# Edge mask of a graph attention block: scatter by thirds into three tables, six in flight, tables filled during the layernorm

## The chip, the cores and the metric

The kernel runs on one core of a Trainium2 chip. The metric is the device time of one execution in microseconds (us). The core has five engines that run their own instruction streams and meet at semaphores: TensorE (PE in the profile; PEld is its weight load), VectorE (DVE), ScalarE (ACT), GpSimd (POOL) and SyncE (SP), which here only issues DMAs. Sixteen DMA engines move data between HBM and SBUF.

## The reference

The part that matters is the mask. 12288 edges (src, dst, type) are written one after another into a 384 x 384 matrix that starts at minus infinity; where two edges name the same cell, the later one stays. The diagonal gets the value of the last type where no edge has written it.

```python
w = jax.nn.softplus(edge_type_weights)                 # 4 values
mask = jnp.full((N, N), -jnp.inf, dtype=dtype)         # N = 384
mask = mask.at[src, dst].set(w[edge_type - 1])         # 12288 edges
mask = mask.at[idx, idx].set(jnp.where(jnp.isneginf(diag), w[3], diag))
scores = jnp.einsum('hnd,hmd->hnm', q2, k2) * scale + mask[None]   # 16 heads of 64
attn = jax.nn.softmax(scores, axis=-1)
```

Around it: x (384 x 1024) goes through a layernorm, three projections of 1024 x 1024 (v, q, k), three inner projections, the attention above, an output projection with residual, a second layernorm and a gated FFN of width 512 with two hidden layers.

## The kernel before

Every float32 product is made of three TensorE products of a high and a low half. ScalarE makes the high half of a weight unit (`split_hi`, L455, 128 x 1024), VectorE or GpSimd the low half (`w_lo`, L651, L393, L426), in a ring of four slots that SP refills (L302, L333). Units 0 to 7 are the v projection, 8 to 15 its inner projection, 16 to 31 q and k, 32 to 47 the inner q and k of two heads each, interleaved with the attention.

The mask is made beside the projections. An edge gets a code, src * 384 + dst, and the codes go to HBM and come back broadcast to all partitions in `rows` (L316), in 6 groups of 16 edge tiles. A tile is 128 edges, one in each partition, and there are 96. For each tile VectorE compares its 128 codes with those of the 512 edges from its own start on (L760, `compare`) and counts equal ones that come later; an edge with a later twin is sent to a spare cell. `keep` and `locate` (L767, L773) turn the count into the address `cell`. One unit of VectorE's loop handles three tiles, and 32 units cover all 96, one for each weight unit of TensorE.

GpSimd first makes the 96 values per partition, `evalue` (L397 to L402), after the softplus of the weights; writes the empty table with its diagonal to HBM (L404) and waits for it; and then issues one indirect DMA for each tile (L412), 128 elements of 4 bytes. At most `WINDOW` = 4 are in flight: tile t waits until tile t-4 has landed. This is also why a comparison spans 4 tiles: the scatter of a tile may overtake those of the next three, and what is further away is ordered by the wait.

```python
for t in range(ETILES):
    pool.wait_ge(cells, t + 1)
    if t >= WINDOW:
        pool.wait_ge(scattered[t % WINDOW], 16 * (t // WINDOW))
```

When all have landed, GpSimd reads the table back (L416) and adds a bias row to `xs` (L421, three instructions of 128 x 1024). VectorE waits for the table (`mask_in`) and then adds the mask to the scores of head 0, tile after tile (`mask_scores`, L852). TensorE makes the scores of head 0 (L1125), eight more products, and then the scores of head 1, each of which needs the bank that `mask_scores` of head 0 has read.

## Time and profile before

| | us |
|---|---|
| median of 3 runs | 405.99 (405.01 to 406.28) |
| the profiled execution, its own time | 406.77 |
| its span in the trace | 405.0 |
| TensorE busy | 355.1 |
| VectorE busy | 311.1 |
| ScalarE busy | 207.7 |
| GpSimd busy | 202.7 |

A row of the timeline gives the start in us from the start of the span, the duration, the engine and the program's line, the operation with output and inputs, and in brackets how long the engine had stood idle before and what ended that. POOL spans are rough. The 1.8 us between the span and the run's own time lie outside the trace.

### The profile page before, as it was taken

Reading aid. Unit: us, or ns where it says so; the run is one execution under the profiler, and the core shown is the slowest. Engines: PE = TensorE matmul, PEld = TensorE weight load, DVE = VectorE, ACT = ScalarE, POOL = GpSimd, SP = SyncE. Lnnn points to the kernel's source line nnn. Section 1 sums busy time; section 2 is a strip of 40 time slices with the busy share of each in tenths; the row PEclk is TensorE's granted clock in tenths of the full one; section 3 lists DMA queues with packets and bytes.
Section 4 is the critical chain, followed back from the end, with each engine's and each line's share of the span. In section 5 each row is a group of like instructions: output and inputs, shape, how many; then the busy total and the mean of one; then the engine's idle time right before and its main releaser. Section 6 shows DMA issues by size and latency. Waiting matters only on the chain.

```text
span 405.0 us, 6143 instructions
## 1 busy us (share of the span) xinstructions
PE 355.1 (88%) x1934; PEld 326.4 (81%) x1934; DVE 311.1 (77%) x762; ACT 207.7 (51%) x366; POOL 202.7 (50%) x157
## 2 busy tenths in 40 slices
PE   6599999999999999400699999999988999899896
PEld 6599988899999999400698989989967887599774
DVE  4899999999999995200668878768777697787737
ACT  3574434253333435100477888788776745754540
POOL 2264547777567778776524324424423000799300
PEclk9699999999999999855699999999999999999899
DMA  8874496584765445401113333233146344151004
GB/s 306 277 268 170 111 245 180 150 255 153 239 232 157 122 140 176 110 0 9 52 52 93 109 88 91 84 112 92 64 133 239 124 142 169 53 171 40 0 2 155
DMA packets 18332, 54.31 MB, mean 134 GB/s; under 512 B 5504, under 2 KB 5632, under 8 KB 17536
## 3 DMA queue, kind: packets, MB, share of 16 engines
q1 hardware_dynamic: 14528, 52.47, 40.4%
q0 software_dynamic: 3360, 1.24, 1.5%
q8 instruction: 16, 0.26, 0.3%
q10 hardware_dynamic: 416, 0.25, 0.2%
q14 instruction: 12, 0.10, 0.1%
HBM read 48.53 MB, written 2.26 MB: 125 GB/s over the span
## 4 chain that ended last, share of the span: by engine, by line
PE 59%; DVE 14%; issue 8%; ACT 7%; DMA 6%; POOL 4%; DVEq 1%; ACTq 0%; POOLq 0%
PE bank L1044 26%; PE bank L1058 14%; PE bank L1259 9%; DMA table<-evalue,cell 4%; POOL table L412 4%; PE bank L1148 3%; DVE prob L852 3%; PE bank L1294 3%; PE bank L1125 2%; PE bank L1138 2%; DVE stats L660 1%; ACT q L538 1%; ACT prob L544 1%; DVE k_lo L832 1%; ACT w_hi L455 1%
## 5 line engine op out<-in xcount | busy, mean ns | idle before, releaser
L412 POOL DMA_INDIRECT table<-evalue,cell x96 | 105.5, 1099 | 47.8 <-issue 21.6
L455 ACT ACTIVATE w_hi<-stage 128x1024 fp32r<-128x1024 f32 x56 | 59.1, 1058 | 18.2 <-PE bank L1058 11.6
L760 DVE SCALAR_TENSOR_TENSOR junk<-rows,ecode,later 128x512 bf16<-128x512 f32 (+1 forms) x96 | 66.4, 742 | 0.0
L426 POOL TENSOR_TENSOR w_lo<-stage,w_hi 128x1024 fp32r<-128x1024 f32 x14 | 33.5, 2395 | 64.2 <-ACT w_hi L455 64.2
L1044 PE MATMUL bank<-xt_hi,w_hi 128*128 128x384 f32 x184 | 61.6, 335 | 0.2 <-POOL w_lo L393 0.2
L1044 PE MATMUL bank<-xt_hi,w_lo 128*128 128x384 f32 x184 | 61.5, 334 | 0.0
L1044 PE MATMUL bank<-xt_lo,w_hi 128*128 128x384 f32 x184 | 61.5, 334 | 0.0
L544 ACT ACTIVATE prob<-prob,negmax 128x384 f32<-128x384 f32 x48 | 29.2, 610 | 40.6 <-DVE negmax L852 40.5
L651 DVE TENSOR_TENSOR w_lo<-stage,w_hi 128x1024 fp32r<-128x1024 f32 x39 | 47.8, 1229 | 2.8 <-ACT w_hi L455 2.8
L852 DVE CUSTOM_DVE_ANT_0 prob<-bank,mask 128x384 f32<-128x384 f32 x48 | 24.6, 547 | 28.7 <-DMA mask<-table 28.7
L1044 PE MATMUL bank<-qk_hi,w_lo 128*128 128x384 f32 x128 | 44.0, 344 | 0.0
L1044 PE MATMUL bank<-qk_hi,w_hi 128*128 128x384 f32 x128 | 43.9, 343 | 0.0
L494 ACT ACTIVATE qk_hi<-bank,col 128x384 f32 (+1 forms) x24 | 13.9, 581 | 57.6 <-PE bank L1044 56.1
L1044 PE MATMUL bank<-qk_lo,w_hi 128*128 128x384 f32 x128 | 43.3, 339 | 0.0
L1125 PE MATMUL bank<-k_hi,q 128*128 128x384 f32 x48 | 17.0, 355 | 29.0 <-DVE negmax L852 28.8
L868 DVE TENSOR_TENSOR pt_lo<-bank,pt_hi 128x384 fp32r<-128x384 f32 x48 | 24.4, 549 | 21.0 <-ACT pt_hi L550 21.0
L1044 PEld LDWEIGHTS bank<-xt_hi,w_hi 128*128 128x128 f32 x184 | 34.5, 188 | 0.6 <-POOL w_lo L393 0.5
L1044 PEld LDWEIGHTS bank<-xt_lo,w_hi 128*128 128x128 f32 x184 | 34.5, 188 | 0.0
L1044 PEld LDWEIGHTS bank<-xt_hi,w_lo 128*128 128x128 f32 x184 | 34.5, 188 | 0.0
L1125 PEld LDWEIGHTS bank<-k_hi,q 128*128 128x128 f32 x48 | 9.4, 196 | 29.6 <-issue 29.6
L445 POOL TENSOR_TENSOR w_lo_b<-stage_b,w_hi_b 128x1024 fp32r<-128x1024 f32 x5 | 12.5, 2522 | 26.4 <-DVE xn L696 26.4
L1044 PEld LDWEIGHTS bank<-qk_hi,w_lo 128*128 128x128 f32 x128 | 24.5, 191 | 0.0
(142 smaller groups left out, 856.2 us busy)
## 6 DMA issues: line engine op xcount, KB each, us to landing
stage<-in_weights SPq DMA_DIRECT2D x64, 512.0 KB, 3.6
rows<-codes SPq DMA_DIRECT2D x5, 1216.0 KB, 7.5
stage_b<-in_weights SPq DMA_DIRECT2D x8, 512.0 KB, 5.1
xs<-in_x SPq DMA_DIRECT2D x3, 512.0 KB, 5.1
table<-evalue,cell POOLq DMA_INDIRECT x96
k_hi<-k_hi SPq DMA_DIRECT2D x8, 192.0 KB, 4.3
k_lo<-k_lo SPq DMA_DIRECT2D x8, 192.0 KB, 4.5
out<-yt SPq DMA_DIRECT2D x6, 256.0 KB, 2.0
```

The costliest lines, as they stand in the source:

```text
L412: pool.indirect_dma_start(out=table, out_offset=bass.IndirectOffsetOnAxis(ap=cell[:, t:t + 1], axis=0), in_=evalue[:, t:t + 1], in_offset= ...
L426: pool.tensor_tensor(w_lo[:, slot], stage[:, slot], f32(w_hi[:, slot]), ALU.subtract).then_inc(lo_ready, 1)
L455: nc.scalar.activation(w_hi[:, slot], stage[:, slot], ACT.Copy).then_inc(hi_ready, 1)
L544: nc.scalar.activation(prob[:, hh, s], prob[:, hh, s], ACT.Exp, scale=-1.0, bias=negmax[:, hh, s:s + 1], accum_out=psums[:, hh, s:s + 1]). ...
L651: nc.vector.tensor_tensor(w_lo[:, slot], stage[:, slot], f32(w_hi[:, slot]), ALU.subtract).then_inc(lo_ready, 1)
L760: nc.vector.scalar_tensor_tensor(out=junk[:, d, 0:w], in0=rows[:, g % 2, lo:lo + w], scalar=ecode[:, t:t + 1], in1=later[:, 0:w], op0=ALU. ...
L852: nc.vector.tensor_tensor_reduce(prob[:, hh, s], bank[2 + s][:, 0:NODES], mask8[:, s], -SCALE, 3e38, ALU.add, ALU.min, negmax[:, hh, s:s + ...
L868: nc.vector.tensor_tensor(pt_lo[:, m], bank[PROB_BANKS[hh][m]][:, 0:NODES], f32(pt_hi[:, m]), ALU.subtract).then_inc(pt_l, 1)
L1044: last = nc.tensor.matmul(dst[:, 0:NODES], wp[:, slot, w], ap[:, a0 + k], start=n == 0, stop=n == last_n)
L1058: last = nc.tensor.matmul(dst[:], ap[:, a0 + k, a], wp[:, slot, c], start=k == 0 and m == 0, stop=k == 2 * pairs - 1 and m == 2)
L1125: last = nc.tensor.matmul(bank[2 + s][:, 0:NODES], q2[:, j % 2, h % 2, s * P:(s + 1) * P], k2[:, j % 2, h % 2], start=n == 0, stop=n == 1)
L1259: last = nc.tensor.matmul(dst[:, 0:NODES], hi[:, u % RING, columns(k)], acts[m][:, a0 + k], start=k == 0 and m == 0, stop=k == kt - 1 and ...
```

## The change

The edges are cut into three thirds of 4096, and each third has a table of its own in HBM. Unit u now handles tile u of each third, instead of tiles 3u, 3u+1 and 3u+2. Tiles of different thirds can never meet in a cell of one table, so six scatters fly (`FLYING`) while a table sees two, and a comparison spans 2 tiles (256 codes) instead of 4. The codes come in 8 groups of 4 units, 3 x 640 columns each. The order of the tables is restored at the end: VectorE lays tables 1 and 2 over table 0 where they hold a value.

Beside this:
- The three tables are filled with "absent" by three DMAs issued by GpSimd while the layernorm runs. The diagonal goes into table 0 by a small DMA from ScalarE's queue (3 elements in each partition).
- GpSimd, not VectorE, makes the edges' codes, offsets and a 0/1 map for each type; VectorE, not GpSimd, makes the values (`evalue`) and the low halves of weight units 0, 1 and 2.
- ScalarE's queue takes the DMAs of the codes and of the four type weights, ScalarE splits weight unit 1 ahead of the transposed activations, and its Exp and Ln of the softplus come ahead of unit 2.
- The table read becomes five DMAs under two semaphores, the first two for node tile 0.

```diff
-WINDOW = 4
-GROUP = 16
+TABLES = 3
+THIRD = EDGES // TABLES
+WINDOW = 2
+FLYING = TABLES * WINDOW
+GROUP = 4
...
+            pool.wait_ge(x_sem[2], 16)
+            for t in range(TABLES):
+                pool.dma_start(table_nat[:, t], mask8[:]).then_inc(table_in, 16)
...
-            pool.dma_start(table_nat, mask8[:]).then_inc(table_in, 16)
-            pool.wait_ge(table_in, 16)
+            pool.wait_ge(values, 4)
+            pool.wait_ge(diag_in, 16)
+            pool.wait_ge(table_in, 16 * TABLES)
...
-                pool.wait_ge(cells, t + 1)
-                if t >= WINDOW:
-                    pool.wait_ge(scattered[t % WINDOW], 16 * (t // WINDOW))
+                if t % PER_UNIT == 0:
+                    pool.wait_ge(cells, t + PER_UNIT)
+                if t >= FLYING:
+                    pool.wait_ge(scattered[t % FLYING], 16 * (t // FLYING))
...
-            pool.dma_start(mask8[:], table_nat).then_inc(mask_in, 16)
+            pool.dma_start(mask8[:, 0], table_nat[:, 0, 0]).then_inc(mask_in[0], 16)
+            pool.dma_start(over[:, :, 0], table_nat[:, 1:TABLES, 0]).then_inc(mask_in[0], 16)
+            pool.dma_start(mask8[:, 1:NT], table_nat[:, 0, 1:NT]).then_inc(mask_in[1], 16)
+            for t in range(1, TABLES):
+                pool.dma_start(over[:, t - 1, 1:NT], table_nat[:, t, 1:NT]).then_inc(mask_in[1], 16)
...
+                    act.wait_ge(diag_ready, 1)
+                    act.wait_ge(table_in, 16 * TABLES)
+                        act.dma_start(table_diag, diag3[:]).then_inc(diag_in, 16)
...
+                w = min(WINDOW * P, THIRD - P * u)
...
-                        out=junk[:, d, 0:w], in0=rows[:, g % 2, lo:lo + w], scalar=ecode[:, t:t + 1],
+                        out=junk[:, d, 0:w], in0=rows[:, g % 2, d, lo:lo + w], scalar=ecode[:, t:t + 1],
...
+            def lay_over(s):
+                for t in range(TABLES - 1):
+                    nc.vector.tensor_scalar(present[:, t], over[:, t, s], -0.5 * ABSENT, None, ALU.is_gt).then_inc(found, 1)
+                for t in range(TABLES - 1):
+                    dve.wait_ge(found, (TABLES - 1) * s + t + 1)
+                    if t:
+                        dve.wait_ge(laid, (TABLES - 1) * s + t)
+                    nc.vector.copy_predicated(mask8[:, s], present[:, t], over[:, t, s]).then_inc(laid, 1)
+                dve.wait_ge(laid, (TABLES - 1) * (s + 1))
...
+            dve.wait_ge(mask_in[0], 32)
+            lay_over(0)
+            mask_scores(0, 0, 0)
+            dve.wait_ge(mask_in[1], 16 * TABLES)
+            for s in range(1, NT):
+                lay_over(s)
                 mask_scores(0, 0, s)
```

GpSimd ahead of its first scatter, in the program before (`w_72` are the four type weights after the softplus, `mask_58` is `mask8`):

```order
L393 TENSOR_TENSOR w_lo<-stage,w_hi 128x1024 [waits hi_ready] x3
L397 TENSOR_SCALAR evalue<-place_of,w_72 128x96 [waits w8_ready,e_ready]
L399 TENSOR_SCALAR epart<-place_of,w_72 128x96
L401 TENSOR_TENSOR evalue<-evalue,epart 128x96 [waits values]
L399 TENSOR_SCALAR epart<-place_of,w_72 128x96 [waits values]
L401 TENSOR_TENSOR evalue<-evalue,epart 128x96 [waits values]
L399 TENSOR_SCALAR epart<-place_of,w_72 128x96 [waits values]
L401 TENSOR_TENSOR evalue<-evalue,epart 128x96 [waits values]
L404 DMA table<-mask_58 128x3x384 [waits empty,values]
L412 DMA table<-evalue,cell 147968x1 [waits cells,table_in]
```

And in the changed program:

```order
L412 DMA table<-mask_58 128x3x384 [waits x_sem2]
L412 DMA table<-mask_58 128x3x384 x2
L415 CAST ecol<-ecol_i 128x288 [waits ecol_in]
L417 TENSOR_SCALAR ecode<-ecol 128x96 [waits e_ready]
L418 TENSOR_SCALAR place_of<-ecol 128x96
L419 TENSOR_SCALAR evalue<-ecol 128x96
L420 TENSOR_SCALAR base<-base 128x96
L422 TENSOR_TENSOR ecode<-ecode,ecol 128x96 [waits e_ready]
L423 TENSOR_TENSOR place_of<-place_of,evalue 128x96
L424 TENSOR_TENSOR base<-base,spare 128x96
L426 TENSOR_TENSOR eshift<-ecode,base 128x96 [waits e_ready]
L428 TENSOR_SCALAR is_type<-place_of 128x96 x4
```

The table fill stands first, nothing of 128 x 1024 is left there, and the value arithmetic is gone from GpSimd. The row that follows is the first scatter, `L440 DMA table<-evalue,cell 443136x1`, which waits for `table_in`, `cells`, `diag_in` and `values`.

VectorE between the softplus and its loop, in the changed program:

```order
L774 TENSOR_TENSOR w_lo<-stage,w_hi 128x1024 [waits hi_ready]
L792 SCALAR_TENSOR_TENSOR junk,cnt<-rows,ecode,later 128x256 [waits rows_in0,e_ready,consts]
L792 SCALAR_TENSOR_TENSOR junk,cnt<-rows,ecode,later 128x256 x2
L818 SCALAR_TENSOR_TENSOR w_72<-spx 128x4 [waits sp_act]
L799 SCALAR_TENSOR_TENSOR kept<-cnt,eshift 128x3 [waits cmp_done]
L822 TENSOR_SCALAR w_72<-w_72 128x4 [waits w8_ready]
L805 TENSOR_TENSOR cell<-kept,spare 128x3 [waits kept_ready]
L825 TENSOR_SCALAR diag_76<-ones_75,w_72 128x3 [waits w8_ready]
L826 TENSOR_SCALAR evalue<-is_type,w_72 128x96
L829 SCALAR_TENSOR_TENSOR evalue<-is_type,w_72,evalue 128x96 [waits values] x3
L774 TENSOR_TENSOR w_lo<-stage,w_hi 128x1024 [waits hi_ready]
L809 SCALAR_TENSOR_TENSOR qk_lo<-bank,col,qk_hi 128x384 [waits act_hi,cols_in]
```

The first row is the low half of weight unit 1, the last but one that of unit 2: between them stand the wait for the first group of codes, the values and the diagonal.

VectorE where the mask comes in, in the changed program, from node tile 1 on (before, the `ISA prob,negmax` rows stood alone):

```order
L948 TENSOR_SCALAR present<-over 128x384 [waits mask_in1]
L948 TENSOR_SCALAR present<-over 128x384
L953 COPY_PREDICATED mask_58<-present,over 128x384 [waits found]
L953 COPY_PREDICATED mask_58<-present,over 128x384 [waits laid,found]
L887 ISA prob,negmax<-bank,mask_58 128x384 [waits laid,s_done]
```

Four instructions stand ahead of each of the three additions of the mask.

## Rows read from the trace of the kernel before

**Rows 1.** The page: busy time of each engine, and TensorE's granted clock.

```profile
PE 355.1 (88%) x1934; PEld 326.4 (81%) x1934; DVE 311.1 (77%) x762; ACT 207.7 (51%) x366; POOL 202.7 (50%) x157
...
PEclk9699999999999999855699999999999999999899
```

**Rows 2.** Who waited for whom: us in total, times, longest us.

```profile
PE bank L1125 <- DVE negmax L852: 28.8, 1, 28.8
DVE prob L852 <- DMA mask<-table: 28.7, 1, 28.7
...
POOL table L412 <- DMA table<-evalue,cell: 20.5, 21, 5.4
```

**Rows 3.** The chain that ended last, 186 to 196 us: start, us, what.

```profile
187.75 2.12 DMA table<-evalue,cell
...
190.45 4.41 DMA mask<-table
```

**Rows 4.** Timeline of TensorE around its gap, columns as told above.

```profile
166.63 0.34 PE L1044 MATMUL bank<-qk_lo,w_hi 128*128 128x384 f32 x1
195.78 0.66 PE L1125 MATMUL bank<-k_hi,q 128*128 128x384 f32 x1 [28.82 <-DVE negmax L852]
...
197.84 0.52 PE L1044 MATMUL bank<-qk_hi,w_lo 128*128 128x384 f32 x1
```

**Rows 5.** TensorE by stretches: length, busy (count), granted clock, DMA share, GB/s.

```profile
170.00:172.00 2.00, 0.00 (x0) 0.50 0.04 5
195.00:200.00 5.00, 4.22 (x13) 0.50 0.01 3
```

**Rows 6.** The scatters' line: duration ns min/median/max, first and last start us.

```profile
L412 POOL DMA_INDIRECT table<-evalue,cell x96: 952/961/1873, 40.1 to 187.8; - x96
```

**Rows 7.** Timeline of GpSimd, scatters and the bias additions.

```profile
43.22 0.95 POOL L412 DMA_INDIRECT table<-evalue,cell  x1 [0.30 <-issue]
...
55.11 1.03 POOL L412 DMA_INDIRECT table<-evalue,cell  x1 [5.41 <-DMA table<-evalue,cell]
...
65.64 1.52 POOL L412 DMA_INDIRECT table<-evalue,cell  x1 [0.30 <-issue]
67.46 1.37 POOL L412 DMA_INDIRECT table<-evalue,cell  x1 [0.30 <-issue]
...
97.80 0.95 POOL L412 DMA_INDIRECT table<-evalue,cell  x1 [0.30 <-issue]
...
191.27 6.97 POOL L421 TENSOR_TENSOR xs<-xs,rowvec 128x1024 f32<-128x1024 f32 x3
```

**Rows 8.** Timeline of VectorE beside them.

```profile
65.10 1.22 DVE L651 TENSOR_TENSOR w_lo<-stage,w_hi 128x1024 fp32r<-128x1024 f32 x1
...
67.25 0.75 DVE L760 SCALAR_TENSOR_TENSOR junk<-rows,ecode,later 128x512 bf16<-128x512 f32 x1
...
97.79 0.61 DVE L777 SCALAR_TENSOR_TENSOR qk_lo<-bank,col,qk_hi 128x384 fp32r<-128x384 f32 x1
...
149.23 0.15 DVE L773 TENSOR_TENSOR cell<-kept,spare 128x3 int32<-128x3 f32 x1
...
149.83 0.48 DVE L760 SCALAR_TENSOR_TENSOR junk<-rows,ecode,later 128x256 bf16<-128x256 f32 x1
...
153.39 0.15 DVE L773 TENSOR_TENSOR cell<-kept,spare 128x3 int32<-128x3 f32 x1
...
197.09 1.71 DVE L863 TENSOR_SCALAR prob<-prob,rsums 128x384 f32<-128x384 f32 x2
...
201.14 0.40 DVE L863 TENSOR_SCALAR prob<-prob,rsums 128x384 f32<-128x384 f32 x1
```

**Rows 9.** DMA issues from 14 to 15.5 us: count, KB each, median us to landing.

```profile
rows<-codes SPq DMA_DIRECT2D x2, 1216.0 KB, 7.6
```

**Rows 10.** Timeline in the first layernorm, GpSimd and VectorE.

```profile
10.84 2.34 POOL L393 TENSOR_TENSOR w_lo<-stage,w_hi 128x1024 fp32r<-128x1024 f32 x1 [6.79 <-ACT w_hi L455]
...
10.99 2.21 DVE L685 TENSOR_TENSOR tmp<-tmp,ve 128x1 f32<-128x1 f32 x1
```

More of the change, by code:

```diff
@@ L155, in gnn_ffn @@
         assert at[0] <= nc.sbuf_usable_end, at[0]
+        at[0] = shared + 3 * 4 * NODES * 4
+        over = place("over", [P, TABLES - 1, NT, NODES], F32, 4)
+        at[0] += 2 * NT * NODES * 4
+        present = place("present", [P, TABLES - 1, NODES], I32, 4)
         at[0] = shared + NT * FEAT * 4
@@ L321, in _ @@
             for g in range(8):
-                load_group(g, {2: 2, 4: 3, 5: 4, 6: 5}.get(g), first=g == 0)
+                load_group(g, g if g >= 2 else None, first=g == 0)
             def copy_keys(j, jb):
@@ L478, in layernorm @@
                         deviation(s + 1)
+                    else:
+                        split_hi(1, 1, 1)
             def turned_hi(n):
```

148 lines of the change are left out of this document (80 added, 68 removed).

## The prediction

> **What bounds the kernel now.** I read the page first: TensorE is busy 355.1 of 405.0 us, and its granted clock falls in two places, in the second of the 40 slices (10 to 20 us) and in the slices from 162 to 202 us [rows 1]. A kernel that is 88% busy on one engine has its gain in the gaps, so the next view is who waited for whom. One wait stands out: TensorE waited 28.8 us, once, for VectorE's `negmax`, and VectorE waited 28.7 us, once, for the table to come back from HBM [rows 2]. The chain of waits at that place leads back through the table's read, 4.41 us, to the last scatter, issued at 187.75 us and landed 2.12 us later [rows 3]. TensorE's own timeline shows the price: a product at 166.63, the next at 195.78, 28.82 us idle, and the six score products done at 197.84 [rows 4]. The clock had gone to the half level within the gap, 0.50 from 170 us on, and was still there from 195 to 200 us [rows 5]. So the time is set by the end of the scatters. Call T the moment when the last scatter has landed: 187.75 + 2.12 = 189.87 us. TensorE resumes its projections at 197.84, T + 8.0. All behind that is the same program and moves as a block; all that happens ahead, on TensorE and VectorE, only counts if it moves T or the 8.0 us behind it.
>
> **What sets T.** There are 96 scatters, 952 ns at the least and 961 in the median [rows 6], with 0.30 us between two that nothing holds up. 96 x 0.96 + 95 x 0.30 = 120.7 us. They begin at 40.1 [rows 6] and the last instruction ends at 188.7: 148.6 us. The rest, 27.9 us, has two parts. One is waiting for the scatter four places back: 20.5 us over 21 waits [rows 2], of which 0.30 each would have passed anyway, some 14.5 us. The longest ended at 55.11 (5.41 us): it was for the scatter issued at 43.22, which took over 11 us to land [rows 7]. The other, some 13.4 us, is scatters that took longer than 0.96. Here the two timelines have to be laid beside each other. The scatter of 65.64 took 1.52: VectorE had been at `w_lo` from 65.10 to about 66.2. That of 67.46 took 1.37: VectorE was in a comparison from 67.25 to about 67.9. That of 97.80 took 0.95, with `qk_lo` on VectorE from 97.79 [rows 7, 8]. The first two read both inputs from SBUF, the third reads one from a bank of PSUM. The stretch is what was left of the VectorE instruction when the scatter began.
>
> The cells are not what holds the scatters. The last addresses are ready at 153.39 [rows 8], 34 us before the last scatter.
>
> **The change, step by step.**
>
> *Start of the scatters.* Before, 40.1 us. After, they wait for four things. The tables' fill is issued at 9 to 12 us and nothing later depends on its end before about 20 us. The first cells, the values and the diagonal all come behind the first group of codes. Before, the two groups were issued at 14.6 us and landed 7.6 us later in the median [rows 9]; I take 22.2 us, since the 1.7 MB of fill now share the DMA engines, and the codes go out a little earlier. Three comparisons of 256 columns follow: a row of that width exists, 0.48 us of which 0.41 pass before the next may start [rows 8], so 1.2 us. The softplus' end and the diagonal's values are some seven small instructions, 1.0 us by estimate, the issue 0.5. The diagonal's DMA, 384 elements, is bounded below by a scatter's 2.1 us in a quiet memory [rows 3] and above by the 7.6 us of a load in the busy one [rows 9]. I take 3.6, nearer to the scatter, since it is of that size: 28.5 us. Range 27 to 33.
>
> *Pace.* The 120.7 us stay. At a pace of 1.26 four in flight let a landing take 5.0 us before anybody waits, six 7.6. The 21 waits come to 0.98 us each, so nearly all end within the 2.5 us more; only the one that ended at 55.11 clearly doesn't. I keep 1 us of the 14.5 (bounds 0 and 14.5). The stretch goes the other way: now all 96 scatters fall beside a busy VectorE, not 79, 13.4 x 96/79 = 16.3, while the comparisons shrink (0.75 and 0.48 [rows 8], less 0.07 of overlap each: 0.68 to 0.41), and leave VectorE idle between units, since TensorE sets 4.16 us for a unit (149.23 to 153.39 [rows 8]). I take 13 (bounds 5 and 16.3). Last scatter's end 28.5 + 120.7 + 1 + 13 = 163.2; it began at 162.2 and lands 2.1 to 4.5 us later: T = 165.0. That is 24.9 us earlier. The cells, 153.4 at the latest, stay ahead.
>
> *The front.* Weight unit 0's low half leaves GpSimd. In its 2.34 us VectorE's 128 x 1 product took 2.21, nearly all of it waiting [rows 10], so the layernorm ends some 2 us earlier. Against that, unit 2's low half stands behind the codes on VectorE and may hold TensorE back by 0 to 3 us. Either way it costs or gives nothing at the end: TensorE waits at the gap, and what it gains earlier it waits longer there. The cover goes only if T falls below about 158.
>
> *VectorE's comparisons.* 96 x (0.68 - 0.41) = 26 us less work, all of it beside TensorE's products, worth nothing but the shorter stretches. The eight loads of codes instead of six are 0.98 MB each; each is issued two units, 8 us, ahead of need against the 7.6 us that a larger one took [rows 9], so a small wait of VectorE is possible and hidden while the last scatter (162.2) trails the last cells (153.4) by 9 us.
>
> *Behind T.* This is what the change adds on the path. The read of node tile 0 is two DMAs: 0.6 us to get going as before, 0.8 for one more issue, 4.4 to land [rows 3]: T + 5.8. Then VectorE runs four instructions of 128 x 384 ahead of each of three additions of the mask. The two tests are costed at 0.40 (a scalar operation of that size [rows 8]), the predicated copies at 0.55 (bounds 0.40, and 0.75, the 512-column comparison), with 0.1 for each of three hand-overs: 2.2, and 0.5 for the addition. 3 x 2.7 = 8.1 gives T + 13.9, and two half-clock products with their hand-over 0.8: T + 14.7 if nothing is in the way. The other end: GpSimd adds the bias right behind its five issues, three instructions in 6.97 us [rows 7], which would begin at about T + 4.6 and run into the whole of it. What this does to a VectorE instruction on SBUF stands at 197.09: two scalings took 1.71, where one takes 0.40 [rows 8]. If each bias addition stops one VectorE instruction, that is 5.5 us more: T + 20.2. I take the middle, T + 17.5, against T + 8.0 before: 9.5 us given back.
>
> The Trainium skill (SBUF — State Buffer, "Who interferes with whom") says that a VectorE instruction with two SBUF inputs contends with a GpSimd instruction that reads SBUF, and that the one that comes second is blocked for the other's whole length. It speaks against this change at its tail, and by it the end is T + 20.2, not T + 17.5. The trace agrees with it at 65.64, 67.46 and 197.09 [rows 7, 8].
>
> **The sum.** 24.9 - 9.5 = 15.4 us. The profiled execution took 406.77 (span 405.0), so 391.4 for its like; it lies 0.78 above the median of 405.99, so 390.6.
>
> **The rivals.**
>
> *The scatters keep up with the cells.* TensorE's 4.16 us per unit leave 1.39 for a scatter, and 1.26 is possible. Then T is the last cells, 153.4 less up to 2 for the front, plus the scatters of one unit (3.8) or two (7.6) and a landing of 2.1: 157 to 161. T = 158 gives 175.5, 22.3 us, 383.7. For it: the scatter of 97.80 began beside `qk_lo` and wasn't stretched [rows 7, 8], and units 1 to 7 and 16 to 31 all have one. Against: of 0.39 us to spare in a unit, one stretch of 0.4 or 0.5 takes all.
>
> *Each bias addition stops a lay-over instruction.* T + 20.2: 24.9 - 12.2 = 12.7 us, 393.3; with codes late by 3.5 us, 396.8. For it: 197.09 and 10.99, where VectorE waited for GpSimd's end. Against: the tests follow each other without a wait between them, so they may slip through together.
>
> *The pace stays, and the end is slower.* If what held the scatters was not the four in flight, or six jam the queue as four did, the pace is before's 148.6 us: 28.5 + 148.6 = 177.1, T = 179 to 180, and the tail decides. At T + 17.5 it is 197.5, no change; with the blocked tail T + 20.2 = 200.2, which is 2.4 us slower, 408.4. It decides from T = 180 on. For it: a landing of 11 us, as that of 43.22, stops six in flight too, and more 4-byte writes at a time may make more such. Against: there is one such wait in 96, and 0.98 us is the mean of all.
>
> That the change does not do what it says would show as no scatter ahead of 40 us; nothing in the order of instructions speaks for it.
>
> **Chances.** Forecast, middle tail: 0.50. Keeping up: 0.22. Blocked tail: 0.20. Pace stays: 0.08, of which 0.05 slower and 0.03 without change. A measurement of this kernel tells 0.3%, 1.2 us, from no change. The range takes in T from 157 to 170 with tails of 14.7 to 20.2: 381 to 399 leaves out the pace rival and the last of the others. Faster 0.92, same 0.03, slower 0.05.
>
> **What would show it.** The first scatter's start near 28.5; the scatters' mean duration near 1.09 us with hardly an idle time put down to the landing of another; the last start near 162; TensorE's gap behind the eighth product of unit 35 shrunk from 28.8 to some 15; and VectorE's tests and copies behind the table read longer than 0.4 and 0.55 wherever a bias addition runs. It would be wrong if the diagonal's DMA or the codes hold the start beyond 33, if landings run above 8 us, or if the predicated copy costs far more than 0.75.

## The result, and the profile of the changed kernel

The changed kernel takes 400.48 us in the median of 4 runs (398.41 to 401.16), the one before 405.64 on the same chip. The ratio is 0.9867, with an interval of 0.9836 to 0.9897: faster by 5.2 us. The forecast was 390.6, so the sign is right and two thirds of the gain are missing. 400.48 lies above the range too, by 1.5 us. On a second chip the same kernel stood at 0.9908 [0.9875, 0.9941]. All times and ratios here and below are of executions in the fast state alone; the profiled executions of experiment 5 and of its repeat (402.90 and 401.04 us) are in the slow one, over 1.5% above the fastest of their kernel.

The profiled execution took 400.83 us, its span is 399.1. Its page first: busy time and the granted clock, as in [rows 1].

```profile
PE 357.0 (89%) x1934; PEld 327.9 (82%) x1934; DVE 293.2 (73%) x772; ACT 207.9 (52%) x366; POOL 202.4 (51%) x170
...
PEclk9698999999999999965699999999999999899999
```

VectorE has 18 us less to do and TensorE's work is the same, so the 5 us must come out of a gap. The granted clock still falls there, to 0.6 and 0.5 in the slices from 170 to 200 us. The view of waits shows it, beside [rows 2]:

```profile
PE bank L1176 <- DVE negmax L887: 19.7, 3, 16.8
...
POOL table L440 <- DMA table<-diag: 16.0, 1, 16.0
...
DVE present L948 <- DMA over<-table: 8.9, 1, 8.9
...
POOL table L440 <- DMA table<-evalue,cell: 4.7, 12, 1.4
```

Two rows answer to those of before: TensorE's long wait fell from 28.8 to 16.8 us, and the scatters' waits for landings from 20.5 us over 21 waits to 4.7 over 12. Two are new. GpSimd waits 16.0 us for the diagonal ahead of the first scatter. Behind the last one VectorE waits for the copies of three tables, 8.9 us, and TensorE waits three times for `negmax`, not once.

The chain that ended last, at its start (start, us, what):

```profile
8.91 5.71 DMA codes<-ncode
...
14.64 9.29 DMA rows<-codes
...
24.07 1.30 DVE junk L792 x6
...
26.01 8.25 DMA table<-diag
...
34.29 0.79 issue
35.08 1.12 POOL table L440
```

and at its end, beside [rows 3]:

```profile
170.00 2.48 DMA table<-evalue,cell
...
173.09 0.59 POOL mask L444
173.68 3.99 DMA over<-table
177.69 6.34 DVE present L948 x2
```

The last scatter has landed at 170.00 + 2.48 = 172.48 us. That is T, 17.4 us earlier than before. What lies between T and the next projection is in the timelines of GpSimd, VectorE and TensorE:

```profile
176.56 6.98 POOL L453 TENSOR_TENSOR xs<-xs,rowvec 128x1024 f32<-128x1024 f32 x3
```

```profile
177.69 6.34 DVE L948 TENSOR_SCALAR present<-over 128x384 int32<-128x384 f32 x2 [8.86 <-DMA over<-table]
183.95 1.27 DVE L953 COPY_PREDICATED mask<-present,over 128x384 f32<-128x384 int32 x2
185.43 0.56 DVE L887 CUSTOM_DVE_ANT_0 prob<-bank,mask 128x384 f32<-128x384 f32 x1 [0.22 <-DVE mask L953]
...
185.92 0.62 DVE L948 TENSOR_SCALAR present<-over 128x384 int32<-128x384 f32 x2
```

```profile
186.14 0.66 PE L1176 MATMUL bank<-k_hi,q 128*128 128x384 f32 x1 [16.77 <-DVE negmax L887]
...
191.91 0.52 PE L1095 MATMUL bank<-qk_hi,w_lo 128*128 128x384 f32 x1
```

The same two tests (L948) take 6.34 us at 177.69 and 0.62 us at 185.92. What differs beside them is what GpSimd does: its three bias additions run from 176.56 to 183.54, and the tests end with them, at 184.0. TensorE resumes at 191.91, T + 19.4, where before it was T + 8.0. So 17.4 us were won at T and 11.5 given back behind it, which is the 5.9 us between the two profiled executions.

One more row, the scatters' line, beside [rows 6] (duration ns min/median/max, first and last start in us):

```profile
L440 POOL DMA_INDIRECT table<-evalue,cell x96: 954/1027/2010, 35.1 to 170.0; - x96
```

I call the time from first to last start the stretch: it is 134.9 us, where it was 147.6.

### The profile page after: what moved, and what is told of

Same layout as the page of the kernel before. It is cut to its first block, busy times and chain, and to the rows that moved or that the text cites. A ratio compares the mean times of both kernels' runs of the same rounds, so it can differ in the third digit from the quotient of the medians.

```text
span 399.1 us, 6111 instructions
## 1 busy us (share of the span) xinstructions
PE 357.0 (89%) x1934; PEld 327.9 (82%) x1934; DVE 293.2 (73%) x772; ACT 207.9 (52%) x366; POOL 202.4 (51%) x170
## 4 chain that ended last, share of the span: by engine, by line
PE 27%; DMA 19%; DVE 18%; POOL 15%; issue 13%; ACT 6%; DVEq 1%; ACTq 0%; POOLq 0%
POOL table L440 15%; DMA table<-evalue,cell 12%; PE bank L1310 8%; PE bank L1109 6%; DVE prob L887 4%; PE bank L1199 3%; PE bank L1095 3%; PE bank L1345 3%; DMA rows<-codes 2%; DMA table<-diag 2%; PE bank L1176 2%; PE bank L1189 2%; DVE present L948 2%; ACT prob L583 2%; ACT q L577 1%
## 5 line engine op out<-in xcount | busy, mean ns | idle before, releaser
L440 POOL DMA_INDIRECT table<-evalue,cell x96 | 105.8, 1102 | 46.1 <-issue 25.3
L583 ACT ACTIVATE prob<-prob,negmax 128x384 f32<-128x384 f32 x48 | 29.2, 610 | 31.1 <-DVE negmax L887 30.9
L792 DVE SCALAR_TENSOR_TENSOR junk<-rows,ecode,later 128x256 bf16<-128x256 f32 (+1 forms) x96 | 41.4, 481 | 4.5 <-DMA rows<-codes 4.5
L1095 PEld LDWEIGHTS bank<-xt_hi,w_lo 128*128 128x128 f32 x184 | 35.1, 191 | 0.0
L809 DVE SCALAR_TENSOR_TENSOR qk_lo<-bank,col,qk_hi 128x384 fp32r<-128x384 f32 x24 | 14.8, 617 | 21.9 <-ACT qk_hi L534 21.9
L1176 PEld LDWEIGHTS bank<-k_hi,q 128*128 128x128 f32 x48 | 9.3, 194 | 21.6 <-issue 17.5
```

The source lines that it names most:

```text
L440: pool.indirect_dma_start(out=table, out_offset=bass.IndirectOffsetOnAxis(ap=cell[:, t:t + 1], axis=0), in_=evalue[:, t:t + 1], in_offset= ...
L583: nc.scalar.activation(prob[:, hh, s], prob[:, hh, s], ACT.Exp, scale=-1.0, bias=negmax[:, hh, s:s + 1], accum_out=psums[:, hh, s:s + 1]). ...
L792: nc.vector.scalar_tensor_tensor(out=junk[:, d, 0:w], in0=rows[:, g % 2, d, lo:lo + w], scalar=ecode[:, t:t + 1], in1=later[:, 0:w], op0=A ...
L1095: last = nc.tensor.matmul(dst[:, 0:NODES], wp[:, slot, w], ap[:, a0 + k], start=n == 0, stop=n == last_n)
L1176: last = nc.tensor.matmul(bank[2 + s][:, 0:NODES], q2[:, j % 2, h % 2, s * P:(s + 1) * P], k2[:, j % 2, h % 2], start=n == 0, stop=n == 1)
```

## The experiments

Every kernel is the changed one with one edit, unless said otherwise. The kernel before has medians from 405.3 to 407.8 us on the chips used, so I compare ratios to the kernel before, measured on the same chip: the changed kernel itself is 0.9867 and 0.9908. Experiments 1 to 4 ran on one chip, 5 to 8 on another, the repeats with 9 and 10 on a third, 11 to 14 on a fourth. In the traces one mark is easier to read than T: the start of the first mask read, which GpSimd issues as soon as T is reached (173.09 in the changed kernel, 190.45 before). I call the time from there to TensorE's next projection the tail: 7.4 us before, 18.8 in the changed kernel. Marks come from one execution of each kernel. In seven traces of kernels that are the same up to the first scatter, that scatter starts between 33.4 and 35.6 us, so a shift of 1 us in one trace shows nothing by itself.

**1. Without the diagonal.** The DMA of the diagonal and the wait for it are left out (the table lacks these values).

```diff
-            pool.wait_ge(diag_in, 16)
...
-                    act.wait_ge(diag_ready, 1)
-                    act.wait_ge(table_in, 16 * TABLES)
...
-                        act.dma_start(table_diag, diag3[:]).then_inc(diag_in, 16)
```

> The DMA of the diagonal and the wait for it are left out, so cells of the diagonal that no edge names stay absent. Theory A (the start of the scatters is set by that DMA, 8.25 us from issue to landing, and the pace does not depend on the start): the first scatter starts at about 27.4 us, when the values are ready, instead of 35.1; the last at 162.5 instead of 170.0, and the time falls by 7.7 us to about 392.8. Theory B (the scatters would have caught up anyway, since VectorE's cells or the landings pace them): the last scatter starts after 167 and the time falls by less than 3 us.

398.17 us, 0.9795 [0.9724, 0.9866]. The first scatter starts at 27.95 instead of 35.08, and the last at 166.30 instead of 170.00: half of what the start gives is lost again. The timeline of GpSimd shows one place:

```profile
27.95 1.83 POOL L439 DMA_INDIRECT table<-evalue,cell  x1 [8.78 <-DVE evalue L825]
30.08 1.23 POOL L439 DMA_INDIRECT table<-evalue,cell  x1 [0.30 <-issue]
31.62 0.99 POOL L439 DMA_INDIRECT table<-evalue,cell  x1 [0.30 <-issue]
34.63 0.96 POOL L439 DMA_INDIRECT table<-evalue,cell  x1 [2.02 <-DVE cell L801]
```

The fourth scatter needs the second unit's cells and waited 2.0 us for them, to 34.63. Three scatters at 1.26 us fill 3.8, so a start ahead of 30.8 buys nothing as long as the cells come then.

**2. Bias additions later.** GpSimd starts them when the first head's mask additions are done.

```diff
+                pool.wait_ge(masked, NT)
                 pool.wait_ge(normed, 2 * s + 2) if s < 2 else pool.wait_ge(normed_2, 2)
```

> GpSimd's three bias additions wait until the mask has been added to the three node tiles of head 0. Theory A (the first two tests of the lay-over took 6.34 us only because the bias additions held the shared SBUF interface): both tests take about 0.7 us together, the tail from the last landing to TensorE's first product behind the scores falls from 19.4 to about 13.8 us, and the time falls by 5.5 us to about 395. Theory B (the tests wait for their data, or the copies are what costs): the tail stays above 18 us and the time does not change.

401.3 us, 0.9886 [0.9852, 0.992]: no change against the changed kernel, but not for want of effect. The tests took 0.63 us and the tail fell from 18.8 to 14.25 us. Then the additions held something else. GpSimd and VectorE, right behind:

```profile
184.15 7.27 POOL L454 TENSOR_TENSOR xs<-xs,rowvec 128x1024 f32<-128x1024 f32 x3 [10.05 <-issue]
```

```profile
184.12 5.06 DVE L899 TENSOR_SCALAR prob<-prob,rsums 128x384 f32<-128x384 f32 x2
189.09 0.54 DVE L888 CUSTOM_DVE_ANT_0 prob<-bank,mask 128x384 f32<-128x384 f32 x1
```

Two scalings that take 0.75 us in the changed kernel took 5.06, and head 1's mask additions came that much later. The block had moved, not gone.

**3. Four scatters in flight.**

```diff
-                if t >= FLYING:
-                    pool.wait_ge(scattered[t % FLYING], 16 * (t // FLYING))
+                if t >= 4:
+                    pool.wait_ge(scattered[(t - 4) % FLYING], 16 * ((t - 4) // FLYING + 1))
```

> Each scatter waits for the one four places back instead of six; all else as changed. Theory A (two more in flight took away most of the 20.5 us of waits for a landing): the stretch from the first scatter's start to the last's grows from 134.9 us to about 143 to 147, and the time grows by 8 to 12 us to 409 to 412, slower than before. Theory B (six in flight brought nothing, the shorter comparisons set the pace): no change, 400 to 401.

417.15 us, 1.0296 [1.0239, 1.0352], slower than the kernel before. In its views of waits and of the scatters' line:

```profile
POOL table L440 <- DMA table<-evalue,cell: 24.1, 20, 4.1
```

```profile
L440 POOL DMA_INDIRECT table<-evalue,cell x96: 952/959/2007, 33.7 to 184.2; - x96
```

The stretch is 150.5 us. So six in flight are worth 15.6 us of stretch against the changed kernel (16.5 against experiment 2 on the same chip), more than the 8 to 12 us expected, and without them the change would have lost.

**4. The four-tile comparison back.** The window, and with it the columns of a comparison, from 256 to 512.

```diff
-GROUP_COLS = (GROUP + WINDOW - 1) * P
+WIDE = 4
+GROUP_COLS = (GROUP + WIDE - 1) * P
-                w = min(WINDOW * P, THIRD - P * u)
+                w = min(WIDE * P, THIRD - P * u)
```

> The comparison spans four tiles (512 codes, 7 tiles of codes loaded for 4) instead of two; the cells it drops are ones that the order of the tables would settle anyway. Theory A (a scatter that begins while VectorE reads two SBUF inputs waits for that instruction's end): the mean scatter grows from 1.10 us to about 1.13 to 1.16, the last starts 2 to 5 us later, and the time grows by 2 to 5 us to 402.5 to 405.5. Theory B (the comparison's width does not matter to GpSimd): the mean stays at 1.10 and the time within 1 us of 400.5.

404.82 us, 0.9989 [0.9965, 1.0013]. The stretch is 138.7 us, 3.8 more, and by the ratios the two-tile comparison is worth 3.3 to 4.9 us. Only a part of it is what I had expected, scatters held by the wider comparison: they are busy for 107.0 us where the changed kernel has 105.8, and of the rest 1.8 us are waits for cells that come later. The split isn't firm, since the changed kernel's repeat is busy for 104.6 and experiment 2 for 101.8.

**5. Bias additions on VectorE,** ahead of its wait for the mask.

```diff
-            pool.wait_ge(bo_in, 16)
...
-                pool.tensor_tensor(xs[:, s], xs[:, s], rowvec[:], ALU.add).then_inc(xbo, 1)
...
+            dve.wait_ge(bo_in, 16)
+            for s in range(NT):
+                dve.wait_ge(normed, 2 * s + 2) if s < 2 else dve.wait_ge(normed_2, 2)
+                nc.vector.tensor_tensor(xs[:, s], xs[:, s], rowvec[:], ALU.add).then_inc(xbo, 1)
             dve.wait_ge(mask_in[0], 32)
```

> The changed kernel with its three bias additions taken from GpSimd and put on VectorE just ahead of the wait for the mask, where VectorE idles 8.86 us in the changed kernel's trace (168.8 to 177.69). An operation of their kind and size (two float32 inputs, 128x1024) takes 1.21 us on VectorE in that trace (L774), so the three end near 172.5, before the mask is there. Theory A (the additions on GpSimd hold VectorE's two tests for 6.34 us, and nothing else waits there): both tests come as the mask reads land, at about 0.62 us, TensorE resumes near 14.0 us behind the last landing instead of 19.4, and nothing is blocked behind it, so the gain is 5 to 6 us: 395.0. Theory B (what held the tests are the two mask reads or the DMA writes of the tables, not GpSimd's additions): the tests stay at 6 us and the time within 1 us of 400.5. Theory C (the block is a symptom, the real end is the second mask read, which lands later): gain 2 to 3 us, 398.

398.4 us from two executions, 0.9767 [0.9708, 0.9827]; all four lie 6 us apart. The tail was 14.3 us as theory A has it, but the stretch 142.2 instead of 134.9. I measured it again, beside the unedited changed kernel:

> The changed kernel with the three bias additions on VectorE in its wait for the mask, once more and in more rounds, since four executions lay 6 us apart. Theory A (the additions were what held the tests; the long scatter stretch of the profiled execution, 142 us, was chance): tail near 14.5 instead of 19.4 us, scatter stretch 134 to 139 us, and 4 to 5 us less than the unedited changed kernel beside it, 0.975 of the kernel before. Theory B (VectorE or GpSimd is slowed by the edit in the scatter loop too): stretch 142 us again and within 1.5 us of the unedited one.

397.2 us, 0.9807 [0.9764, 0.985], 4.1 us less than the unedited kernel beside it. Its timelines of GpSimd and VectorE:

```profile
169.18 4.34 POOL L440 DMA_INDIRECT table<-evalue,cell  x1 [0.30 <-issue]
173.81 0.96 POOL L440 DMA_INDIRECT table<-evalue,cell  x1 [0.30 <-issue]
```

```profile
169.19 3.48 DVE L954 TENSOR_TENSOR xs<-xs,rowvec 128x1024 f32<-128x1024 f32 x3
```

A scatter that started 0.01 us ahead of the additions took 4.34 us instead of 0.96: it waited for all three. This scatter of 4.33 or 4.34 is in the traces of both executions, and in those of 7 and 10 below, which have the same edit. The stretch without it is 134.8 us here. In the first one it is 138.9, and the 3.9 us more have no cause that I can show, but they are not the edit's: all four traces from that chip (5 to 8) have 137.0 to 139.5 us without the held scatter, where kernels with the same loop and diagonal have 133.7 to 136.8 elsewhere, and the kernel before is slowest there too, at 407.8. The tail is 15.6 us here, as VectorE waits 2.56 us for the second mask read.

> The changed kernel itself, unedited, on the chip of the three others of this group, so that they can be compared with it and not through the kernel before alone. It was 400.48 us and 0.987 of the kernel before; single executions of it and of its variants lie some 4 us apart. All theories: 0.985 to 0.989 of the kernel before. What its trace adds: whether the first and last scatter (35.1 and 170.0) and the tail (19.4 us) are the same in another execution.

The unedited kernel: 401.67 us, 0.9908, with a start of 35.35, a stretch of 136.2 and a tail of 18.8. The miss is no accident of one execution.

**6. Edge weights first.** VectorE makes `w8`, the diagonal's values, `evalue` and the third unit's low part ahead of the first comparison.

```diff
-            compare(0)
             dve.wait_ge(sp_act, 2)
...
             first_split_lo(2)
+            compare(0)
+            keep(0)
+            locate(0)
```

> The changed kernel with VectorE's operations on the edge weights (w8, the diagonal's column, the four that make evalue, and the third unit's low part) put ahead of the first comparison, into its 3.69 us wait for the rows of codes. The diagonal's DMA can then be issued near 22.5 instead of 26.0. Theory A (the start of the scatters is set by the diagonal's DMA, whose 8.25 us from issue to landing are its own): the first scatter starts at 31 to 32 instead of 35.1, cells of the second unit are there by then, the last one starts 3 to 3.5 us earlier, and the time falls by 3.5 us to 397.0; TensorE's 2.6 us wait for the third unit's low part goes too, which is worth nothing, since TensorE idles 16.8 us before the scores. Theory B (the DMA is slow because it stands in the same traffic as the rows and the weights, and lands when that has drained): landing near 34 as before, time within 1 us of 400.5.

401.96 us, 0.9856 [0.982, 0.9893]: no change. The timelines of ScalarE and GpSimd:

```profile
21.53 0.38 ACTq L543 DMA_DIRECT2D table<-diag  x1
```

```profile
34.33 1.12 POOL L440 DMA_INDIRECT table<-evalue,cell  x1 [15.35 <-DMA table<-diag]
```

Issued 4.5 us earlier, the diagonal let the first scatter go only 0.75 us earlier: it took 12.0 us to land. The cells and TensorE were some 5 us earlier in this kernel, and TensorE waited 22.7 us at its gap for it, not 16.8.

**7. Both of these,** the edits of 5 and 6.

> Both edits, the bias additions on VectorE in its wait for the mask, and the edge weights ahead of the first comparison. One moves the start of the chain of scatters, the other shortens what is behind its end, and nothing between them is shared: if both theories A hold the gains add, 3.5 and 5.5 us, to 391.5. If TensorE or VectorE becomes the bound in between (comparisons that fall behind the scatters), less than the sum: 393 to 395.

400.74 us, 0.9811 [0.9773, 0.9849], start 35.2: nothing beyond what the additions alone give. The diagonal went out at 21.4 and took 13.0 us.

**8. Second group of rows later,** behind two weight loads.

```diff
             load_rows(0)
-            load_rows(1)
...
+                    if uu == 1 and first:
+                        load_rows(1)
```

> The changed kernel with the second group of rows of codes (960 KB) loaded behind two of the weight loads instead of at once behind the first group. In the changed kernel both groups, weights and 1.7 MB of table fill are in flight between 9.5 and 25 us. Theory A (the first group's 9.3 us and the diagonal's 8.25 us from issue to landing are long because of this traffic): the first group lands 1 to 2 us earlier, the diagonal's DMA too takes 2 or more us less, the scatters start near 32, and the time falls by 2 to 3 us, to 398. Theory B (each transfer's time is its own, and the queue in order): start at 34.5 to 35.1, time within 1 us of 400.5.

401.04 us, 0.9819 [0.9782, 0.9856], an interval that overlaps that of the changed kernel. The first rows came no sooner (9.34 us to landing), but the diagonal did:

```profile
27.53 0.38 ACTq L544 DMA_DIRECT2D table<-diag  x1
```

```profile
32.52 1.32 POOL L441 DMA_INDIRECT table<-evalue,cell  x1 [14.75 <-DMA table<-diag]
```

Issued 1.5 us later than in the changed kernel, it let the scatters go 2.6 us earlier: it landed after 4.2 us, not 8.25. The gain didn't reach the end: the stretch is 138.9 us, and TensorE resumes at 194.1, later than in the changed kernel.

The diagonal in all traces, these and those below (us):

```
second rows       kernels              issued            landed
behind the first  7 and 6              21.4 and 21.5     34.4 and 33.5
behind the first  changed, 10 others   25.9 to 27.8      32.6 to 34.9
later             12, 13 and 8         22.0, 24.0, 27.5  31.1, 31.9, 31.7
```

The moment of landing hardly moves with the issue, and it moves with the second rows. How busy the DMA engines are in its flight doesn't tell its length: their share is 0.80 in the changed kernel (26.0 to 34.3) and 0.64 here (27.5 to 31.7), but in experiment 4 they are full (27.0 to 32.7) and it takes 5.8 us. Which transfer it stands behind is not shown.

**9. Table fill behind the edge arithmetic.**

```diff
-            pool.wait_ge(x_sem[2], 16)
-            for t in range(TABLES):
-                pool.dma_start(table_nat[:, t], mask8[:]).then_inc(table_in, 16)
...
                 pool.tensor_scalar(is_type[:, n], place_of[:], float(n), None, ALU.is_equal).then_inc(e_ready, 1)
+            for t in range(TABLES):
+                pool.dma_start(table_nat[:, t], mask8[:]).then_inc(table_in, 16)
```

> The changed kernel with the three table fills (1.7 MB) issued behind GpSimd's arithmetic on the edges, at 16.6 to 19, instead of at 9.5. In the changed kernel's trace the DMA engines move 400 to 430 GB/s without a gap from 9 to 19.5 us, then less. Theory A (the fill, that the change put there, takes its share of full DMA engines from the x, weight and rows transfers: 1.7 MB at 420 GB/s is 4 us): the rows land 1.5 us earlier, near 22.3, the diagonal can be issued near 24.3 and lands by 31, the scatters start 2.5 to 4 us earlier, and the time is 2 to 4 us less than the unedited one's. Theory B (the fill is hidden, or only trades places: landing later it keeps the diagonal's DMA back instead): start at 33.5 or later, within 1.5 us of the unedited one.

402.31 us, 0.992 [0.9891, 0.9949]: nothing. The fill moved less than I meant it to, from 9.5 to 12.7 us, since GpSimd no longer waited for x. The comparison began at 24.6, the scatters at 35.7. Whether the fill slows the first rows stays open.

**10. Additions on VectorE and the later fill.**

> Both: bias additions on VectorE in its wait for the mask, fills behind the edge arithmetic. If the additions held the tail (4.5 us) and the fill the start (2 to 4 us), they add, since one is ahead of the chain of scatters and the other behind: 6.5 to 8 us less than the unedited one, 0.97 of the kernel before. If the fill only trades places: 4.5 us less, the same as with the bias additions alone. If the end of TensorE's projections or the pace of the comparisons takes over the bound: the scatters wait for cells, and the sum is less than the parts.

399.08 us, 0.9817 [0.9777, 0.9856], as with the additions alone. Here it was the very last scatter that started beside the additions (171.53, 4.34 us), and the mask reads were issued 3.4 us later for it.

**11. Bias additions in front.** VectorE makes them in its 3.7 us wait for the first rows, when GpSimd does nothing. The bias is loaded ahead of the third weight tile, and GpSimd's additions are gone as in 5.

```diff
+                if u == 2:
+                    sp.dma_start(rowvec[:], bo.partition_broadcast(P)).then_inc(bo_in, 16)
                 sp.dma_start(stage[:, u], weights[u]).then_inc(w_in[u], 16)
...
-            sp.dma_start(rowvec[:], bo.partition_broadcast(P)).then_inc(bo_in, 16)
...
             first_split_lo(1)
+            dve.wait_ge(bo_in, 16)
+            for s in range(NT):
+                nc.vector.tensor_tensor(xs[:, s], xs[:, s], rowvec[:], ALU.add).then_inc(xbo, 1)
```

> The changed kernel with the three bias additions on VectorE in its 3.7 us wait for the first rows of codes (20.4 to 24.1, where GpSimd does nothing), and the bias loaded ahead of the third weight tile so that it is there. Theory A (GpSimd's additions hold VectorE's tests behind the last scatter, and VectorE's additions hold GpSimd's scatter starts ahead of it; where neither runs, nothing is held): tests 0.62 us each, tail 14.0 to 14.5 us instead of 19.4, scatter stretch 134 to 137 us with 104 to 106 us busy, and 4.5 to 5.5 us less than the changed kernel: 0.975 to 0.978 of the kernel before. Theory B (the tail is the second mask read's landing, and the two engines do not hold each other): tail 17 or more, within 2 us of the changed kernel. Theory C (the earlier bias load delays the weights or the rows by its 1.2 us): start near 36.5, gain 3 to 4 us.

396.9 us, 0.9757 [0.9705, 0.9809]. The timeline of VectorE:

```profile
20.34 3.50 DVE L782 TENSOR_TENSOR xs<-xs,rowvec 128x1024 f32<-128x1024 f32 x3
...
178.01 0.63 DVE L948 TENSOR_SCALAR present<-over 128x384 int32<-128x384 f32 x2 [8.35 <-DMA over<-table]
...
181.91 0.63 DVE L948 TENSOR_SCALAR present<-over 128x384 int32<-128x384 f32 x2 [1.30 <-DMA over<-table]
```

Stretch 135.2, tail 14.5, and no scatter or test held by an addition. The second read is the next limit: VectorE waits 1.30 us for it.

**12. The start.** Edge weights first as in 6, second rows later as in 8, and the second unit's cells ahead of that unit's weight split.

```diff
                 compare(n)
+                if n == 1:
+                    keep(n)
+                    locate(n)
                 split_ahead(n // RING, n % RING)
-                keep(n)
-                locate(n)
+                if n > 1:
+                    keep(n)
+                    locate(n)
```

> The changed kernel with three edits at the start: edge weights ahead of the first comparison, the second group of rows behind the second weight load, and the second unit's cells made ahead of that unit's weight split instead of behind it. Theory A (the diagonal lands late because of the second rows on the DMA engines, and the second cells are late because the weight split ahead of them waits for the same traffic): first scatter at 29 to 31 instead of 35.1, no wait for the second cells, last scatter 4 to 5 us earlier at an unchanged stretch of 135 us, and 4 us less than the changed kernel: 0.977 to 0.980. Theory B (the DMA engines are full to 34 us in any order, or the stretch gives back what the start gains because the comparisons pace it): start 33 or later, or start near 30 with a stretch of 139, and within 1.5 us of the changed kernel.

397.87 us, 0.9781 [0.9731, 0.9832]. Start 31.9, stretch 135.9, last start 167.84, 2.2 us ahead of the first profile of the changed kernel and 3.7 ahead of the second. The second unit's cells were there at 31.0. By the ratios the three edits give 3.5 to 5.2 us against the changed kernel. The first alone has 0.4 to 2.1 and the second 1.9 to 3.6, as much when added, and the third was not tried alone, so it isn't shown that they need each other.

**13. Additions in front and the start.**

> All edits of the two kernels before it in this group. Theory A of both: the tail's 5 us and the start's 4 us add, less about 1 us since the additions now stand ahead of the edge weights on VectorE (diagonal issued near 24 instead of 21.5): 8 us less than the changed kernel, 0.967 to 0.972 of the kernel before, near 392.5. If the start's gain is not there, the same as with the additions alone.

394.41 us, 0.9721 [0.9673, 0.977], the best of all. GpSimd's and TensorE's rows:

```profile
32.76 1.29 POOL L442 DMA_INDIRECT table<-evalue,cell  x1 [13.90 <-DMA table<-diag]
...
166.43 0.96 POOL L442 DMA_INDIRECT table<-evalue,cell  x1 [0.30 <-issue]
```

```profile
183.67 0.52 PE L1099 MATMUL bank<-qk_hi,w_lo 128*128 128x384 f32 x1
```

Start 32.8, stretch 133.7, tail 14.5. Against the changed kernel TensorE resumes 8.2 us earlier, where 11 and 12 alone have 4.0 and 2.5; by the ratios, 1.5 to 1.9% are left of the 2.0 to 2.8% that the two have alone. The additions push the diagonal's issue from 21.97 to 23.99, and the start with it.

**14. Additions behind the last landing.** As 5, with VectorE waiting for all scatters first.

```diff
             dve.wait_ge(bo_in, 16)
+            for landed in scattered:
+                dve.wait_ge(landed, 16 * (ETILES // FLYING))
```

> The changed kernel with the bias additions on VectorE behind the landing of the last scatter instead of ahead of it: 3.5 us in the 5.8 us in which GpSimd issues the mask reads and they land. Theory A (VectorE's additions hold GpSimd's scatter starts, and with them behind the last scatter the stretch is 134 to 137 us with 104 to 106 us busy): if GpSimd's plain DMA issues are not held, tail 14.5 us and 4.5 us less than the changed kernel; if they are held too, the first read lands up to 3.5 us later, tail 17 to 18, 1.5 to 2.5 us less. Theory B (the 3.5 us more in the stretch of the earlier kernels were chance): stretch again 138 or more.

396.3 us, 0.9763 [0.9701, 0.9825]. Stretch 133.9 and tail 13.8: where the additions cannot meet a scatter, the scatter of 4.34 us is gone. They began at 170.52 beside GpSimd's issues of the plain reads from 170.91 on, whose rows have their usual 0.59 and 0.76 us: those are not held.

The table gathers the marks (us). "Additions" says where the bias additions ran.

```
kernel                additions         start  last start  stretch  first read  TensorE resumes  tail
before                GpSimd, behind     40.1    187.8      147.6     190.5         197.8         7.4
changed               GpSimd, behind     35.1    170.0      134.9     173.1         191.9        18.8
changed, again        GpSimd, behind     35.4    171.6      136.2     174.3         193.1        18.8
1 no diagonal         GpSimd, behind     28.0    166.3      138.4     170.8         189.6        18.8
2 later               GpSimd, heads      33.4    167.4      134.0     170.6         184.9        14.3
3 four in flight      GpSimd, behind     33.7    184.2      150.5     186.9         205.7        18.8
4 wide comparison     GpSimd, behind     33.5    172.2      138.7     175.0         193.8        18.8
5 on VectorE          VectorE, scatters  34.7    176.9      142.2     179.6         193.9        14.3
5 again               VectorE, scatters  35.6    173.8      138.2     176.6         192.1        15.6
6 weights first       GpSimd, behind     34.3    171.3      137.0     174.1         192.9        18.8
7 5 and 6             VectorE, scatters  35.2    178.1      142.9     180.8         194.9        14.1
8 second rows later   GpSimd, behind     32.5    171.4      138.9     175.3         194.1        18.8
9 fill later          GpSimd, behind     35.7    171.4      135.7     174.2         193.1        18.8
10 5 and 9            VectorE, scatters  34.7    171.5      136.8     177.6         192.2        14.6
11 front              VectorE, front     34.4    169.6      135.2     173.4         187.9        14.5
12 start              GpSimd, behind     31.9    167.8      135.9     170.6         189.4        18.8
13 both               VectorE, front     32.8    166.4      133.7     169.2         183.7        14.5
14 behind             VectorE, behind    33.5    167.5      133.9     170.9         184.8        13.8
```

## Why the prediction was wrong, step by step

Forecast and trace, by its own terms, against the profiled 400.83 (forecast 391.4 for its like):

*Start of the scatters*: 28.5 taken, range 27 to 33, measured 35.1 (33.4 to 35.6 in the seven traces with this front). This is the step that failed, and with 6.6 of 9.4 us most of the miss. Inside it the diagonal's landing was the term mis-sized: 3.6 us "nearer to the scatter, since it is of that size", measured 8.25 (6.6 to 8.3 in those seven). The upper bound of 7.6 stood in the text and was the better value. By the table behind experiment 8 its size was the wrong thing to look at: it landed at 32.6 to 34.9 whether it was issued at 21.4 or at 27.8, and at 31.1 to 31.9 with 960 KB of rows moved out of its way. The rows landed at 23.9 instead of 22.2, 1.7 us. From the landing of the diagonal to the first scatter another 0.8 passed, which the sum left out; the work between rows and issue was 0.6 less than taken.

That start is also not worth its whole length, which the forecast didn't see. By experiment 1, 7.1 us at the start gave 3.7 at the last scatter, since the second unit's cells were not ready.

*Pace*: 133.7 us forecast between first and last start, 134.9 measured, and by its terms too it was nearly right. Landings cost 4.7 us over 12 waits, of which 3.6 would have passed anyway as issue: 1.1 where 1 was taken. Scatters longer than 0.96 us come to 13.6 (105.8 busy, less 92.2) where 13 were taken. What each of the two edits is worth was too low: six in flight 15.6 us of stretch (experiment 3) where 13.5 were counted, the narrow comparison 3.8 (experiment 4) where 3.3 were. The last landing took 2.48 us from its issue, 0.3 less than taken. So T came at 172.5, beyond the 157 to 170 that the range takes in, and by the start alone.

*The front and the comparisons' 26 us*: costed at nothing beside the shorter stretches, and that holds. TensorE was 2.4 us later at its gap (169.04 and 166.63) and then waited 16.8 us there; in experiment 6 it was earlier and waited 22.7.

*Behind T*: T + 17.5 taken as a middle between 14.7 and 20.2, measured T + 19.4, 1.9 us of the miss. There was no middle: the held end is what the changed kernel has, and kernels 2, 11, 13 and 14 the free one. With a mask read 0.6 us behind T, their 13.8 to 14.5 are T + 14.4 to 15.1 against the 14.7 worked out. That this fits so well is partly luck. The tests, copies and addition of a node tile take 2.5 us where 2.7 were taken, and a wait for the second mask read, 0.7 to 1.3 us, is not in the sum. At the held end it is luck too: the forecast let each of three additions stop one instruction, 5.5 us in all, and what came was one hold of 5.7. The doubt that the two tests "may slip through together" fell the other way: together they waited for all three additions. The copies take 0.64 each, not 0.55.

The Trainium skill (SBUF — State Buffer, "Who interferes with whom") had been weighed there: of a VectorE and a GpSimd instruction that need their shared port pair, the later one is blocked whole. The traces agree for the tests beside GpSimd's additions, 6.34 us. The forecast, though, leaned on the section's sentence about VectorE instructions with two SBUF inputs, and the tests have one, as have the scalings of 197.09. For a scatter beside VectorE's additions, the same section of the Trainium skill infers that a `tensor_tensor` doesn't stall a DMA of GpSimd; 4.34 us for 0.96 says otherwise for an indirect one, and the measurement decides. The forecast put its T + 20.2 beside the sum and not in it, and it was 0.8 us from the measurement.

*The rivals*: "each bias addition stops a lay-over instruction", with codes late by 3.5 us, was priced at 396.8. That is the case that came, with a start 6.6 us late instead of 3.5: 393.3 and 6.6 are 399.9. The pace rival is ruled out by the stretch of 134.9 us, and experiment 3 shows that the number in flight makes it. Keeping up with the cells did not happen (the last were there at 156 us, the last scatter started at 170).

## What to carry to other kernels

A small transfer must not be priced by its size. Look at what is issued just ahead of it, and at whether its landing moves when its issue does: here it didn't, so an earlier issue bought next to nothing. Work on an engine with "free time" is free only if it doesn't hold up the engine on the critical path: the bias additions cost 3 to 5 us wherever the other engine had something to do, and nothing of the kind in a stretch where it waited (experiments 11 and 14). An edit at the start of a chain is worth only what the next late thing leaves of it, 3.7 of 7.1 us in experiment 1. And the start in one trace varies by 2 us between executions of the same front, so a gain of 1 us at a mark wants more than one trace.

## What was not expected of the hardware

The hold works in both directions and spans several instructions. A scatter's start waited for three back-to-back VectorE additions, 4.34 us for 0.96, where the first came only 0.01 to 0.02 us behind it in the records of four traces; VectorE's tests, which read one operand from SBUF, waited 5.7 us for three additions of GpSimd. Plain DMA issues from GpSimd (0.59 and 0.76 us) were not held by the same additions. And a write of 384 separate values, 1.5 KB, took 8.25 us, and 12.0 when it went out 4.5 us earlier, to land at nearly the same moment.
